# Routing ten of sixteen groups in pairs, under a loosened order, in a fused tokenizer, attention and mixture-of-experts kernel

## The chip, the cores and the metric

One core of a Trainium2 chip runs the kernel. The metric is the device time of one execution in microseconds. The runs are whole executions; the profile is of one execution on its own.

## What is computed

A batch of 128 elements goes through three stages. B stands for the 128 elements, S for 128 image tokens and 77 text tokens, 205 in all.

```python
# tokenizer, x: (B, 128, 64, 3); every layernorm runs over the last axes
h = relu(conv2d(layernorm(x), conv1_w));  h = relu(conv2d(layernorm(h), conv2_w))
h = relu(conv2d(layernorm(h), conv3_w))                      # 256 channels
res = layernorm(concat([h[:, :128], h[:, 128:]], axis=2)) @ out_w + out_b
h = concat([res, txt], axis=1)                               # (B, 205, 64)
# gated linear attention, a scan over the 205 tokens, with residual
M = f * M + i * outer(v, k);  n = f * n + i * k;  out = sigmoid(o) * (M q / max(|n q|, 1e-6))
h = h + out / rms(out) * norm_scale
# two of 16 experts for every token, with residual and a last layernorm
y = layernorm(h);  w = softmax(top2(y @ gate_w + gate_b))
moe = sum over the two experts e: w_e * (relu(y @ w1[e] + b1[e]) @ w2[e] + b2[e])
return h + layernorm(y + moe) * gamma + beta
```

## The kernel before

The 128 elements are 16 groups of 8 (1640 tokens each). One program per engine is written by hand, in order; nothing is rescheduled. A loop over "turns" pipelines the groups: in turn t the first two convolutions of group t, the third of group t-1, the front part of the attention of t-2 (projections f, i, k, v, q, o, scores, masks) and its back part for t-3 (combine, residual, norm2, token rows and router logits) run side by side on PE (matmul), ACT (roots, copies, projections' results), DVE (norms, masks, closings) and POOL (low parts of the convolutions' inputs, `low`, and the indirect DMAs).

The experts follow behind. DVE chooses the two experts for every token of a segment (`choose`, l. 881, `assign`, l. 913), POOL scatters the token rows into slots sorted by expert (`scatter`, l. 1418), PE works the slots off, POOL gathers the results back to token order (`gather`, l. 1431), and DVE closes a chunk of 13 columns with weights, layernorm and residual (`close_first`, l. 952, `close_last`, l. 970). A segment (l. 29) is a number of groups that are routed together. A slot has four tiles of 128 rows, each tile of one expert. As each of the 16 experts may leave a tile partly empty, one group needs 11 slots, and two together would need 17. A column of 128 tokens takes two indirect DMAs each way, one for each of its experts.

PE works in steps. A step (`expert_steps`, l. 1574) is the hidden product of a slot q (l. 1587), the transposes of slot q+1's x tile (l. 1592) and the result product of slot q-1 (l. 1598). A turn of PE has 12 places, one after each part of its program, at which steps may stand. `plan` (l. 45 to 165) fills a table of them, and from it the places at which SP issues the loads of x tiles (l. 632), the loads of a slot's weights (`load_experts`, l. 546 to 557: the expert's number is read from a table of tiles, one load for each of the four tiles) and the stores of results (l. 639). The same table lists what POOL moves in the four gaps A, B, C, D of its turn (26, 20, 6 and 0 indirect DMAs while convolutions run, 26 in each later), and where chunks are closed: at pass 0 or 1 of a turn. A segment is open to PE from the place at which `open_from` puts it, after its scatter: place 6 for gap A, the next turn's start for B and C. The loads of the rows to be scattered (`load_rows`, l. 614) wait for the scatter of the segment before; SP issues them at `ROWS_AT` (l. 655).

`SIZES = (1,) * 16`: all groups are segments of their own, 176 slots, 196 steps and 23 turns. Weights have four rooms in a ring (`WRING`), and eight more for late segments, made from the convolutions' buffers (`MORE`). The gathered rows have one room, `got`; a gather waits until the chunk before it has been added (`chunk_added`). The lines of the plan that set the steps at one place (NG is 16), the opening, and the wait for the room of the gathered rows:

```python
SIZES = (1,) * 16
...
for _ in range(3 if t >= NG + 3 else 2 if t >= NG and 6 <= here % PLACES < 9 else 1):
...
open_from[s.no] = t * PLACES + (6 if t < NG + 3 else 3, 12, 12, 14)[gap]
...
if c and closed_at.get(c - 1, (99, 0)) > (t, gap):
    break
```

Lines that the change and the steps of the prediction touch: `norm_gains` (l. 759 to 763), the combine (l. 851 to 860), `bias_results` (l. 950), the closings (l. 952 to 977), `evict` (l. 1228 to 1250), `low` (l. 1373 to 1377), the projections on PE (l. 1511).

## Time and profile before

| | |
|---|---|
| median of 3 runs | 2263.46 us (2259.12 to 2264.54) |
| profiled execution | 2256.79 us, span 2255.0 us |
| PE busy | 1833.1 us, 81% |
| DVE busy | 1389.9 us, 62% |
| ACT busy | 1224.9 us, 54% |
| POOL busy | 1107.1 us, 49% |
| mean granted TensorE clock | 0.849 |
| indirect DMAs on POOL | 416 scatters (mean 1149 ns), 416 gathers (mean 981 ns) |

A turn begins with its first conv1 matmul: turn 3 at 239.2, 4 at 328.5, 5 at 420.4, 6 at 538.3, 8 at 775.0, 16 at 1717.3, 17 at about 1813, 18 at about 1924. The last group is chosen at 2014.45. The table is to be read by stage, since the shares are means over parts with very different limits; the rows further below do so.

### The profile page before, as it was taken

To read this page: it belongs to the slowest core of one execution; us is meant where nothing else is said; L and a number is where in the kernel's file an instruction comes from. 1 tells how busy PE (TensorE), PEld (TensorE's weight loads), DVE (VectorE), ACT (ScalarE), POOL (GpSimd) and SP (SyncE) were. 2 spreads that over 40 slices of the span, in tenths; PEclk is the share of its full clock that TensorE was granted. 3 is DMA by queue.
4 is the path that set the end of the run, shared out by engine and by line. 5 is a ranking of instruction groups with operands and counts; after the bars stand their busy time and mean duration, and the time that the engine had idled before them with its cause. 6 is when DMAs were issued, how large, how long until landed. Compare 5 with 4: busy or idle time off the path is not lost. (4 is left out here: it accounts for less than half of the span.)

```text
span 2255.0 us, 33125 instructions
## 1 busy us (share of the span) xinstructions
PE 1833.1 (81%) x9872; PEld 1076.4 (48%) x9872; DVE 1389.9 (62%) x3080; ACT 1224.9 (54%) x2741; POOL 1107.1 (49%) x1035
## 2 busy tenths in 40 slices
PE   4688989899989999999999999989999976544610
PEld 1234444455555555555555555555555545334510
DVE  3345576657776869585959596868776573560024
ACT  2345576566666756575758475657565754232310
POOL 2110122525756657475746464747464764367144
PEclk9899999799989999989999999999997966575555
DMA  4000011234434444354434444444444555446421
GB/s 155 15 17 17 1 44 31 77 91 109 135 104 134 117 116 133 101 138 111 132 106 125 119 124 114 134 112 126 104 123 109 162 133 150 118 109 189 119 62 45
DMA packets 330963, 234.59 MB, mean 104 GB/s; under 512 B 122848, under 2 KB 315232, under 8 KB 330656
## 3 DMA queue, kind: packets, MB, share of 16 engines
q1 hardware_dynamic: 297824, 199.75, 31.9%
q0 software_dynamic: 26624, 26.93, 4.7%
q10 hardware_dynamic: 6336, 5.79, 0.9%
q8 instruction: 79, 1.29, 0.2%
q14 instruction: 100, 0.82, 0.1%
HBM read 169.67 MB, written 62.66 MB: 103 GB/s over the span
## 5 line engine op out<-in xcount | busy, mean ns | idle before, releaser
L1487 PE MATMUL conv_bank<-act,w_hi 128*128 128x512 f16 x2400 | 746.3, 393 | 60.6 <-POOL act L1377 43.9
L1429 POOL DMA_INDIRECT xs_dram<-rows,slot x416 | 477.9, 1149 | 138.9 <-issue 122.7
L1443 POOL DMA_INDIRECT got<-es_dram,slot x416 | 408.1, 981 | 255.3 <-issue 123.9
L1377 POOL TENSOR_TENSOR act<-full,act 128x512 f16<-128x512 f32 x128 | 174.3, 1387 | 678.2 <-ACT act L1103 678.2
L1487 PE MATMUL conv_bank<-act,w_lo 128*128 128x512 f16 x1200 | 469.5, 391 | 0.0
L1487 PEld LDWEIGHTS conv_bank<-act,w_hi 128*128 128x128 f16 x2400 | 236.5, 100 | 371.1 <-issue 109.8
L1239 ACT ACTIVATE xT<-double 128x256 f32<-128x256 f32 x176 | 66.4, 377 | 312.6 <-PE double L1598 237.0
L1487 PEld LDWEIGHTS conv_bank<-act,w_lo 128*128 128x128 f16 x1200 | 119.9, 100 | 155.0 <-issue 17.3
L1587 PE MATMUL double<-xT,expert 64*128 64x128 f32 x1216 | 126.6, 334 | 79.3 <-DVE arena L860 31.4
L1598 PE MATMUL double<-expert,hid 128*128 128x64 f32 x1216 | 182.7, 302 | 4.1 <-ACT hid L1243 4.1
L1598 PEld LDWEIGHTS double<-expert,hid 128*128 128x128 f32 x1216 | 177.3, 224 | 8.0 <-issue 3.9
L1243 ACT ACTIVATE hid<-double,expert 128x128 f32<-128x128 f32 x608 | 172.1, 371 | 9.5 <-issue 9.5
L950 DVE TENSOR_TENSOR o_tile<-o_tile,expert 128x256 f32<-128x256 f32 x152 | 68.5, 451 | 173.0 <-ACT o_tile L1248 172.5
L1587 PEld LDWEIGHTS double<-xT,expert 64*128 64x128 f32 x1216 | 94.3, 216 | 140.2 <-issue 91.2
L1116 ACT ACTIVATE x_room<-conv_bank,cb 128x512 f32<-128x512 f32 x48 | 33.0, 687 | 212.3 <-PE conv_bank L1487 212.3
L1096 ACT ACTIVATE x_room<-x_room,shift,rstd 128x192 f32<-128x192 f32 x256 | 128.7, 606 | 6.7 <-DVE shift L757 6.7
L1592 PE MATMUL double<-ident,x_tile 128*128 128x128 f32 x352 | 91.0, 348 | 42.9 <-DMA x_tile<-xs_dram 42.9
L762 DVE TENSOR_TENSOR full<-h,gam 128x1024 f32<-128x1024 f32 x32 | 39.2, 1225 | 124.7 <-ACT h L1096 124.1
L745 DVE BATCH_NORM_STATS2 stats<-x_room 128x6 f32<-128x192 f32 x256 | 77.0, 373 | 62.5 <-ACT x_room L1116 52.3
L1096 ACT ACTIVATE h<-h,shift,rstd 128x128 f32<-128x128 f32 x256 | 101.9, 493 | 0.2 <-DVE shift L757 0.2
L1103 ACT ACTIVATE act<-full 128x512 f16<-128x512 f32 x128 | 72.0, 626 | 46.1 <-DVE full L763 46.1
L763 DVE TENSOR_TENSOR full<-full,bet 128x1536 f32<-128x1536 f32 (+1 forms) x64 | 95.5, 1491 | 2.2
(259 smaller groups left out, 3383.3 us busy)
## 6 DMA issues: line engine op xcount, KB each, us to landing
expert<-in_experts SPq DMA_DIRECT2D x596, 128.5 KB
x_tile<-xs_dram SPq DMA_DIRECT2D x176, 128.0 KB
es_dram<-o_tile SPq DMA_DIRECT2D x176, 128.0 KB
x_room<-in_x SPq DMA_DIRECT2D x16, 768.0 KB, 4.5
stream<-tok_dram SPq DMA_DIRECT2D x16, 768.0 KB
tok_dram<-tm SPq DMA_DIRECT2D x16, 576.0 KB
xs_dram<-rows,slot POOLq DMA_INDIRECT x416
got<-es_dram,slot POOLq DMA_INDIRECT x416
```

The source lines that it names most:

```text
L745: last = dve.bn_stats(stats[k][:, b, :], source(k, b))
L763: dve.tensor_tensor(full_of(k), full_of(k), gains(k, bet), ALU.add).then_inc(norm_ready[k], 1)
L1096: last = act.activation(source(k, b), source(k, b), ACT.Identity, bias=shift[:, k, b:b + 1], scale=rstd[k][:, b:b + 1])
L1103: last = act.activation(halves(k, 0)[:, b], full_of(k)[:, b], ACT.Copy)
L1243: last = act.activation(hid[hidden % 2][:, n, :], tile[:, n % 2, 128 * (n // 2):128 * (n // 2) + 128], ACT.Relu, bias=experts[WHICH[hidden ...
L1377: last = pool.tensor_tensor(halves(k, 1)[:, w], full_of(k)[:, w], halves(k, 0)[:, w], ALU.subtract)
L1429: pool.indirect_dma_start(xs_dram[s.no % XR], bass.IndirectOffsetOnAxis(ap=slot[0:p, s.no % GR, m, col:col + 1], axis=0), rows[0:p, rows_a ...
L1443: pool.indirect_dma_start(got[0:p, col - first, m, :], None, es_dram[s.no % ER][0:s.slots * QR], bass.IndirectOffsetOnAxis(ap=slot[0:p, s. ...
L1487: mm = pe.matmul(dst, wt[k][:, o:o + T], src[:, half, w_in, :, kh:kh + J], start=(n == 0), stop=(n == last_n))
L1587: mm = pe.matmul(tile[:, n % 2, at_:at_ + 128], wt[q, n, 0:128], xT[q, at_:at_ + 128], start=True, stop=True)
L1592: mm = pe.transpose(tile[:, 1, 256 + 128 * n:384 + 128 * n], x_tiles[turned_ % XRING][:, 2 * n:2 * n + 2, :].rearrange("p n f -> p (n f)") ...
L1598: mm = pe.matmul(tile[:, 0, 256 + 64 * n:320 + 64 * n], hid[result % 2][:, n, :], experts[WHICH[result]][:, n, 128:192], start=True, stop= ...
```

## The change

Sixteen segments become eleven: `SIZES = (2,) * 5 + (1,) * 6`. A pair has 26 columns and 17 slots; 151 slots and 161 steps remain (5 x 17 + 6 x 11 slots), and the program has 24 turns. The steps of turns 5 to 15 fall from 132 to 85, those of turns 16 to 18 rise from 39 to 45, and those after turn 18 from 25 to 31. What stands in the diff with it:

- In the plan: from turn 19 on two steps a place instead of three; in turns 16 to 18 two at places 6, 8 and 9; a gap A of the last turns opens at the next turn. The weights of the late segments are placed one by one, and part of those of the last turns go half to ACT's queue (`SHARED`).
- Rooms: the weights' ring has 7 late rooms instead of 8; `y_square` moves into the norm's room `full[0]`, which is no weights' room any more (before squaring, DVE waits until ACT has read it). `got` becomes two rooms; the second lies in `st`, free after the last attention, and is used from turn 20. A gather waits for the closing of the last chunk in the same room only.
- The loosened order: on DVE `norm_gains(2)` moves behind the first combine, and the normalizer ahead of a result's bias and a mask; on ACT `evict(t, 7)` moves ahead of the inputs and the k projection; on PE step place 7 moves ahead of conv3's second half; on SP the loading of a chunk's stream may move behind a store, and the last group's save and logit loads go from SP's to ACT's queue.

```diff
-                for _ in range(3 if t >= NG + 3 else 2 if t >= NG and 6 <= here % PLACES < 9 else 1):
+                for _ in range(2 if NG <= t < NG + 3 and here % PLACES in (6, 8, 9) or t >= NG + 3 else 1):
...
-                            open_from[s.no] = t * PLACES + (6 if t < NG + 3 else 3, 12, 12, 14)[gap]
+                            open_from[s.no] = t * PLACES + (6 if t < NG + 3 else 12, 12, 12, 14)[gap]
...
-                        if c and closed_at.get(c - 1, (99, 0)) > (t, gap):
+                        if c not in buffer:
+                            buffer[c] = 1 if (t, gap) >= (NG + 4, 0) and c and buffer[c - 1] == 0 else 0
+                        if any(closed_at.get(z, (99, 0)) > (t, gap) for z in buffer if z < c and buffer[z] == buffer[c]):
                             break
...
-            first = 7 if routed < NG + 2 else 11 if routed < NG + 3 else 0
-            weight = after(None, routed * PLACES + first + (q - seg_of_slot[q].slot0) // 3)
+            weight = after(None, routed * PLACES + (6 if routed < NG + 3 else 0) + q - seg_of_slot[q].slot0)
...
-            if routed >= NG + 2:
+            if weight[0] >= (NG + 2) * PLACES + 9:
                 act_weights.setdefault(weight[0], []).append(q)
...
-WRING, MORE = 4, 8
-SIZES = (1,) * 16
+WRING, MORE = 4, 7
+SIZES = (2,) * 5 + (1,) * 6
...
-        XR, ER, GR = 3, 6, 8
+        XR, ER, GR = 3, 6, 6
...
-        got = sb("got", [128, CH, 2, D_])
+        got = [sb("got", [128, CH, 2, D_])[:, :, :, :],
+               st[:, :, :].rearrange("p b s -> p (b s)")[:, 0:CH * 2 * D_].rearrange("p (c k f) -> p c k f", k=2, f=D_)]
...
-        y_square = sb("y_square", [128, CH, D_])
+        y_square = full[0][:, 0:CH * D_].rearrange("p (c f) -> p c f", f=D_)
...
-                if s.width == WMAX:
+                if s.width == WMIN:
                     c.link(dve.tensor_tensor_scan(wide[0][:, 0:w * E], rank_mask[:, :, :].rearrange("p e t -> p (e t)"), wide[3][:, 0:w * E],
                                                   0.0, ALU.mult, ALU.add))
                 else:
...
+                wait(dve, norm_lo_ready[0], min(t + 1, NG))
+                wait(dve, norm_lo_ready[2], min(t, NG))
                 c.link(dve.tensor_tensor(square, y, y, ALU.mult))
...
                     norm_shift(2, t - 1)
-                    norm_gains(2, t - 1, norm_lo_ready[0], t + 1 if on(t) else NG)
                 if on(t - 3):
                     combine(t - 3, 0)
                 bias_results(t, 0)
+                if on(t - 1):
+                    norm_gains(2, t - 1, norm_lo_ready[0], t + 1 if on(t) else NG)
...
+                if on(t - 2):
+                    normalizer(t - 2)
                 bias_results(t, 10)
                 if on(t - 2):
                     mask(t - 2, 2)
-                    normalizer(t - 2)
...
                     forget(t - 2)
+                evict(t, 7)
+                if on(t - 2):
                     inputs(t - 2)
...
-                evict(t, 7)
                 if on(t - 3):
                     turned_copy(t - 3)
+                if t == NG + 2:
+                    save(act, NG - 1)
+                    for s in SEGS:
+                        if s.routed - 1 == t:
+                            load_segment(act, s)
...
-                if lo == first and c:
-                    pool.wait_ge(chunk_added, c)
+                z = max((z for z in range(c) if BUFFER[z] == BUFFER[c]), default=None)
+                if lo == first and z is not None:
+                    pool.wait_ge(chunk_added, z + 1)
+                if lo == first and BUFFER[c]:
+                    pool.wait_ge(filled["hacc"], 2 * NG)
...
+                expert_steps(t, 7)
                 if on(t - 1):
                     conv(3, t - 1, 1)
-                expert_steps(t, 7)
```

What this moves is shown at three places. First POOL, turn 6. L1377 and L1395 are `low`, L1429 and L1448 a scatter, L1443 and L1465 a gather; `act` and `res` are the convolutions' inputs. Before:

```order
L1377 TENSOR_TENSOR act<-full,act 128x8x64 [waits conv_done3,hi_ready2]
L1377 TENSOR_TENSOR act<-full,act 128x8x64
L1443 DMA got<-es_dram,slot 128x64 [waits expert_result_stored2,expert_result_stored3,expert_result_stored1,expert_result_stored0]
L1443 DMA got<-es_dram,slot 128x64 x23
L1443 DMA got<-es_dram,slot 104x64 x2
L1377 TENSOR_TENSOR act<-full,act 128x8x64 [waits conv_done2,hi_ready1]
```

And now:

```order
L1395 TENSOR_TENSOR act<-full,act 128x8x64 [waits conv_done3,hi_ready2]
L1395 TENSOR_TENSOR act<-full,act 128x8x64
L1448 DMA xs_dram<-rows,slot 8704x64 x26
L1395 TENSOR_TENSOR act<-full,act 128x8x64 [waits conv_done2,hi_ready1]
```

Between low of conv3's input and low of conv2's stands the second half of a pair's scatter, in place of the gather of a single group.

Then SP in turn 9, where the next pair's rows are loaded (`rows`, L625; L560 and L561 are the weights, L638 the x tile):

```order
L625 DMA rows<-tok_dram 128x25x64 [waits rows_scattered1]
L625 DMA rows<-tok_dram 80x64
L560 TENSOR_LOAD tile_expert [waits expert_result_ready,tile_experts_made]
L560 ISA x2
L561 ISA
L561 DMA expert<-in_experts 128x257
...
L638 DMA x_tile<-xs_dram 128x256 [waits x_tile_turned,rows_scattered1]
```

Before, the row loads stood at the end of a turn, ahead of the next turn's first x tile:

```order
L619 DMA rows<-tok_dram 128x12x64 [waits rows_scattered0]
L619 DMA rows<-tok_dram 104x64
L632 DMA x_tile<-xs_dram 128x256 [waits x_tile_turned,rows_scattered1]
```

Now the row loads and four weight loads stand between the end of the scatter and the first x tile of the same segment.

Last, POOL behind the last scatter, before:

```order
L1429 DMA xs_dram<-rows,slot 5632x64 [waits rows_loaded1,slots_made,x_tile_turned]
L1429 DMA xs_dram<-rows,slot 5632x64 x25
L1443 DMA got<-es_dram,slot 128x64 [waits expert_result_stored3,expert_result_stored2,chunk_added,expert_result_stored1,expert_result_stored0]
L1443 DMA got<-es_dram,slot 128x64 x23
L1443 DMA got<-es_dram,slot 104x64 x2
```

(three such gathers stand there in all, each with its wait). And now:

```order
L1448 DMA xs_dram<-rows,slot 8704x64 [waits rows_loaded0,slots_made,x_tile_turned]
L1448 DMA xs_dram<-rows,slot 8704x64 x25
L1465 DMA got<-es_dram,slot 128x64 [waits expert_result_stored3,expert_result_stored2,chunk_added,expert_result_stored1,expert_result_stored0]
L1465 DMA got<-es_dram,slot 128x64 x23
L1465 DMA got<-es_dram,slot 104x64 x2
...
L1465 DMA st<-es_dram,slot 128x64 [waits expert_result_stored3,expert_result_stored2,filled_hacc,expert_result_stored1,expert_result_stored0]
L1465 DMA st<-es_dram,slot 128x64 x23
L1465 DMA st<-es_dram,slot 104x64 x2
```

Six gathers follow the scatter now, in the rooms `got`, `got`, `st`, `got`, `st`, `got`.

## Rows read from the trace of the kernel before

**Rows 1.** windows by turn: us, busy us (xcount) by engine, granted clock, DMA share, GB/s

```profile
239.20:328.50 89.30, 82.72 (x417) 42.38 (x416) 54.94 (x118) 57.34 (x103) 14.18 (x10) 0.96 0.11 28
775.00:893.70 118.70, 110.85 (x620) 64.13 (x618) 86.84 (x191) 75.68 (x173) 70.42 (x63) 0.91 0.44 119
1717.30:1813.00 95.70, 82.21 (x455) 52.57 (x454) 60.99 (x152) 60.78 (x139) 57.74 (x56) 0.80 0.50 135
1924.00:2014.50 90.50, 48.32 (x295) 33.67 (x294) 48.13 (x104) 30.46 (x92) 48.98 (x48) 0.65 0.46 118
2014.50:2160.00 145.50, 78.04 (x400) 68.08 (x400) 23.48 (x73) 37.68 (x133) 53.63 (x56) 0.50 0.48 137
```

**Rows 2.** timeline of PE, turn 8, one step: start, us, engine, line, operation

```profile
815.15 0.72 PE L1587 MATMUL double<-xT,expert 64*128 64x128 f32 x8
816.91 0.59 PE L1487 MATMUL conv_bank<-act,w_hi 128*128 128x512 f16 x2
```

**Rows 3.** timeline of PE in the tail, two steps

```profile
2127.28 1.23 PE L1587 MATMUL double<-xT,act 64*128 64x128 f32 x8 [0.60 <-issue]
2131.32 1.23 PE L1587 MATMUL double<-xT,act 64*128 64x128 f32 x8 [0.60 <-issue]
```

**Rows 4.** PE's waits, turn 8: for whom, us in total, times, longest

```profile
PE double L1587 <- DVE arena L860: 3.1, 1, 3.1
PE double L1565 <- ACT o_tile L1248: 2.1, 1, 2.1
```

**Rows 5.** PE's waits, turn 3

```profile
PE double L1522 <- DVE st L830: 6.0, 1, 6.0
```

**Rows 6.** timeline of PE at the first opening, turn 5

```profile
430.89 0.66 PE L1592 MATMUL double<-ident,x_tile 128*128 128x128 f32 x2 [3.75 <-DMA x_tile<-xs_dram]
```

**Rows 7.** timelines of POOL and PE, turn 4 (starts at 328.5)

```profile
345.35 2.35 POOL L1377 TENSOR_TENSOR act<-full,act 128x512 f16<-128x512 f32 x2 [10.71 <-ACT act L1103]
...
373.26 1.54 PE L1511 MATMUL double<-arena,w_proj_f 128*128 128x410 f32 x4
```

**Rows 8.** POOL by line, turn 8: busy us, mean ns, idle before

```profile
L1429 POOL DMA_INDIRECT xs_dram<-rows,slot x27 | 32.1, 1188 | 8.0 <-issue 8.0
```

**Rows 9.** timeline, tail: last choice, gather 14, last indirect DMA

```profile
2014.45 0.37 DVE L886 TENSOR_TENSOR wide<-wide,gate_bias 128x208 f32<-128x208 f32 x1
...
2163.40 0.95 POOL L1443 DMA_INDIRECT got<-es_dram,slot  x1 [69.54 <-DVE stream L961]
...
2235.06 0.98 POOL L1443 DMA_INDIRECT got<-es_dram,slot  x1 [0.31 <-issue]
```

**Rows 10.** timeline: last scatter of segment 14 and the transposes after it

```profile
2018.51 0.99 POOL L1429 DMA_INDIRECT xs_dram<-rows,slot  x1 [0.30 <-issue]
...
2022.86 0.66 PE L1592 MATMUL double<-ident,x_tile 128*128 128x128 f32 x2 [0.70 <-DMA x_tile<-xs_dram]
```

**Rows 11.** timeline of SP's DMA issues, turns 17 and 18

```profile
1848.23 3.68 SPq L557 DMA_DIRECT2D expert<-in_experts  x4
...
1853.69 3.67 SPq L557 DMA_DIRECT2D expert<-in_experts  x4
...
1941.32 1.36 SPq L619 DMA_DIRECT2D rows<-tok_dram  x2
```

**Rows 12.** windows behind two waits of PE, turns 3 and 5

```profile
315.00:328.00 13.00, 10.93 (x46) 5.45 (x47) 12.76 (x25) 5.99 (x15) 6.33 (x3) 0.76 0.01 2
430.90:455.00 24.10, 24.10 (x113) 13.06 (x114) 10.85 (x25) 12.36 (x27) 2.27 (x2) 0.51 0.33 96
```

**Rows 13.** timeline of PE, turn 16 (starts at 1717.3)

```profile
1768.88 1.60 PE L1511 MATMUL double<-arena,w_proj_f 128*128 128x410 f32 x4
```

**Rows 14.** SP's waits, turn 16

```profile
SPq L639 <- DVE o_tile L950: 22.1, 4, 11.1
SPq L551 <- DVE o_tile L950: 3.0, 1, 3.0
```

**Rows 15.** PE's waits after the last choice

```profile
PE double L1572 <- DVE counts L905: 20.8, 1, 20.8
```

More of the change, by code:

```diff
@@ L162, in plan @@
         results.setdefault(out_place[q], []).append(q)
+    shared = {q for qs in act_weights.values() for q in qs}
     moved = {k: [(kind, q) for _, kind, q in sorted(v)] for k, v in moved.items()}
     places = (at_place, moved, act_weights, results)
-    return segs, chunks, seg_of_slot, steps, places, moves, closes, (buffer, before, shared_slot), open_from, t
-WRING, MORE = 4, 8
-SIZES = (1,) * 16
+    return segs, chunks, seg_of_slot, steps, places, moves, closes, (which, before, shared), buffer, open_from, t
+WRING, MORE = 4, 7
+SIZES = (2,) * 5 + (1,) * 6
 PATTERNS = 12 + len(set(SIZES))
@@ L295, in build @@
         wide = [sb(f"wide{k}", [128, WMAX * E]) for k in range(4)]
-        top, other, which, row = (sb(n, [128, WMAX]) for n in ("top", "other", "which", "row"))
+        top, other, which = (sb(n, [128, WMAX]) for n in ("top", "other", "which"))
+        row = which
         row_i, high_i, tile_i = (sb(n, [128, WMAX], I32) for n in ("row_i", "high_i", "tile_i"))
@@ L306, in build @@
         experts = [sb(f"expert{k}", [128, 4, 257])[:, :, :] for k in range(WRING)]
-        for room in (*full, x_room):
+        for room in (full[1], x_room):
             experts.append(room[:, 0:4 * 257].rearrange("p (n f) -> p n f", n=4))
@@ L509, in gathered @@
         def gathered(c):
-            return 32 * sum(hi - lo for _, lo, hi in CHUNKS[:c + 1])
+            return 32 * sum(CHUNKS[z][2] - CHUNKS[z][1] for z in range(c + 1) if BUFFER[z] == BUFFER[c])
         def pieces(s, lo, hi):
@@ L677, in _ @@
                     expert_rows(t, k)
-                if (t, 1) in CLOSE:
+                if (t, 1) in CLOSE and (t, 0) not in CLOSE:
                     load_stream(CLOSE[t, 1])
```

71 lines of the change are left out of this document (37 added, 34 removed).

## The prediction

> **What bounds the kernel now.** I read the windows by turn first, then PE's waits and timeline in single turns, and last POOL, SP and the tail. In a full turn (turn 8, 118.70 us) PE is busy for 110.85 us at a granted clock of 0.91 [rows 1]: PE's own work, 7.9 us of waiting, and 10.7 us lost at the lower clock level of 1.2 GHz (0.09 of the time: the loss is the share by which the granted clock is below 1). The reader is to see that the rows after 1717 differ: PE falls to 82, 48 and 78 us of 96, 91 and 146, at clocks of 0.80, 0.65 and 0.50. There work arrives late, and the engine stands.
>
> So one expert step (a slot's hidden product, the next one's transposes, the last one's result) has two prices. In turn 8 a step's start and the conv behind it stand 816.91 - 815.15 = 1.76 us apart [rows 2]; in the tail two starts stand 2131.32 - 2127.28 = 4.04 us apart [rows 3].
>
> A turn without steps, waits and clock loss: turn 3 gives 89.30 - 6.6 idle - 0.04 x 89.3 = 79.1 us, turn 8 gives 118.70 - 7.9 - 10.7 - 12 x 1.77 = 78.9 [rows 1]. I take 79.4 + 1.77 n for n steps, a little above both, because a wait and the half clock partly fall together.
>
> **The body, turns 4 to 15.** It runs from 328.5 to 1717.3 [rows 1], 1389 us, with 132 steps: 12 x 79.4 + 132 x 1.77 = 1186, so 202 us are waits and half clock. A pair needs 17 slots where two single groups need 22, and the first routing starts later, so the same twelve turns hold 0, 0, 6, 12, 1, 6, 12, 12, 6, 6, 12, 12 steps: 85 in all, and 47 x 1.77 = **-83 us**.
>
> What becomes of the 202? The loosened order takes away two of turn 8's waits [rows 4]: PE's 3.1 us for DVE's combine, which stood behind the two layernorm products at the turn's start, and 2.1 us for ACT's result copy, which stood behind close_root. Two others stay or come: the masks for the scores, up to the 6.0 us of turn 3 [rows 5], and place 7, whose step now stands ahead of conv3 and so meets ACT while it still reads f; I take 2 us, a wait of the size of those taken away. With the clock's loss in proportion I put the four full turns (7, 11, 14, 15) at 10.5 us each instead of 18, 42 in all; turns 4 and 5 at 23 together; turns 8 and 12, which have few steps to cover a chunk's closing and the masks, at 18 each, 36.
>
> Openings are the new cost. Before, a segment opens at the start of a turn, and the first time PE stands 3.75 us for the x tile [rows 6]. With pairs of 26 columns the second half of a scatter falls into gap A of POOL's turn, and the plan opens the slots at place 6 of the same turn. POOL comes to gap A only after the turn's low(2): 345.35 + 2.35 is 19.2 us into turn 4. PE's f projection, right behind place 6, begins at 373.26, 44.7 us in, where no steps stand before it [rows 7]. A scatter costs 1188 ns beside DVE's work [rows 8] and 0.30 us of gap, an indirect DMA in the tail 0.98 and 0.31 [rows 9]: 1.29 to 1.49, and I take 1.38 where all 26 are scatters. So the scatter ends 19.2 + 35.9 = 55.1 us in. From the last scatter to PE's first transpose 3.4 us pass (2018.51 + 0.99 to 2022.86 [rows 10]): PE, which runs in order, stands until 58.5, that is 13.8 us. In turns 9 and 13, where 20 gathers and 6 scatters make 34.3 us, SP stands for the scatter too, then loads the next pair's rows (1.36 us [rows 11]) and issues a slot's weights (4.5 us, below) before the x tile: 19.2 + 34.3 + 5.9 + 3.4 = 62.8, or 18 us of waiting, of which I count 17. Turn 10 has six steps before the place and waits 4.
>
> For the clock an opening costs between 12 us, the 24.1 us at 0.51 behind the wait of turn 5, and 3.1 us, the 13 us at 0.76 behind turn 3's wait of 6.0 us [rows 12]; I take 4.5, nearer to turn 3, since long dense matmuls (f, i, k, conv3) follow here too. Turn 6 then is at 19; turns 9 and 13 have the mask wait and its clock besides (6.0 + 3.1), 30.5 each; turn 10 is at 14 with 5.5 for its other waits. Together 94. The sum is 42 + 23 + 36 + 94 = 195 against 202, **-7**, and the body gains **about 90**. If the full turns keep their 18 us and each opening loses 12 us of clock, it gains 50 (or less); if the openings cost nothing at all, 160.
>
> At this place a page can be weighed. The row shows a scatter at 1188 ns beside DVE's work against 0.98 us for an indirect DMA in the tail. The Trainium skill, "SBUF — State Buffer", section "SBUF: two separate sides", says that DMAs issued from GpSimd get no descriptors written while VectorE runs an operation that holds both ports of a shared pair; it names copies among these. By that rule a scatter that meets DVE's copies would stand for their length, and by it alone an opening could come later than 55 us in; the row's mean over 27 scatters already holds what there is of it, 0.2 us each.
>
> **Turn 16 to the choice of the last group**, from 1717.3 to 2014.45, 297 us. The place-6 opening is here too (on turn 4's clock 62.8 us in, against f at 1768.88, 51.6 us in, [rows 13]), a wait of some 11 to 13 us. The longer chain is SP's. A slot's weights are four loads at addresses read from a table: 1853.69 - 1848.23 = 5.46 us from one slot to the next with a tile load and a store between, about 4.5 without them [rows 11]. Up to the logits of the last group SP must now issue the weights of 45 slots (14, 22 and 9 in the three turns), before 33.5: 11.5 x 4.5 = 52 us more, of which SP's waits in turn 16, 22.1 + 3.0 [rows 14], can take 25. That leaves +27. Three more steps stand ahead of closing 9, and this ahead of the choice on DVE: 3 x 5.46 = +16. Sum **+43**. If those three fit into time in which PE stands anyway, it is +27; at 5.46 per slot, +54. The save and the logit loads of the last group go to ACT's queue; I cost them at nothing, since ACT is busy for 30 of turn 18's 90.5 us [rows 1].
>
> **The tail**, from the choice at 2014.45 to the end at 2255, 240.5 us [rows 9]. Now gather 14 starts at 2163.40, after idling for a closing, and the last indirect DMA at 2235.06 stands 20 us before the end. With the change turns 19 and 20 hold 18 and 13 steps, two at a place. Gather 11 needs the room that closing 10 leaves, and that stands behind 24 steps: 20.8 us for the counts [rows 15] and 24 x 4.04 make 118 us after the choice. Five chunks are left to gather then, 26 x 1.27 = 33 us each; the second gather room spares POOL the closings between them: 118 + 165 + 20 = 303, less some overlap of the first step with the counts, **+60**. If POOL never idled after the last scatter's start, 14 us behind the choice, it were 14 + 7 x 33 + 20 = 265, **+24**; at 4.6 us a step, **+75**.
>
> What else moves costs nothing by itself. The choice of a pair has 16 scans instead of one, and y_square waits for the norm's room, both on DVE, which is busy for 86.84 of turn 8's 118.70 us; the new memset on POOL stands before its first work. Should DVE fill up, the masks would be late first, and that is in the 18 us of turns 8 and 12.
>
> **Sum.** -90 + 43 + 60 = +13, with the rounding of the terms +12. The profiled execution took 2256.8; the median of the runs stands 6.7 us (0.3%) above it. On the median's scale: 2263.5 + 12 = **2275**. The forecast's own range is 2245 to 2305: a low tail and kind openings at one end, 5.46 us a slot and 4.6 a step at the other.
>
> **Rivals.** (1) *The openings are swallowed.* It decides at 42 us: a scatter that ends by then costs PE nothing. For it: 26 moves are only 25 us of busy time, and POOL could start earlier if low(2) comes earlier in the loosened order. Against it: the gap of 0.30 us stands in every row. The body then has 67 us less (94 becomes 27), turn 16 some 16 less: 2275 - 83 = **2192**, faster.
>
> (2) *The clock stays low behind each opening.* Five openings (turns 6, 9, 10, 13, 16) at 12 us instead of 4.5 add 37.5: **2313**, slower. It decides from a wait of about 4 us, turn 5's. For it: that was the same wait, for the same kind of tile, and 24.1 us at 0.51 followed. Against it: turn 3, with the longer wait and the shorter loss. The Trainium skill, "TensorE: Matmul & The Clock Gate", section "HAM oscillation — how this bites in real kernels", says that waits for data between bursts of matmuls throw the engine back to half rate each time, and that half of the throttled time is lost; by that each opening pays turn 5's price. The trace of turn 5 agrees with it (12 us of 24.1 lost).
>
> (3) *No change.* The three steps before the choice go into time in which PE stands anyway (it is busy for 48 of turn 18's 90.5 us): 2275 - 16 = **2259**.
>
> That the change does not do what it says is no case here: the 161 steps and their places stand in its order.
>
> **Chances.** Forecast 0.43, (1) 0.27, (2) 0.17, (3) 0.13. About 0.3% (7 us) is what a measurement of this kernel can tell from no change. Faster by more: all of (1), a fifth of the forecast's case, a sixth of (3): 0.38. Within it: the most of (3) and a little of the forecast: 0.12. Slower: 0.50. Both signs hold much, so the range reaches from the middle of (1)'s case, 2200, to the upper part of (2)'s, 2320.
>
> **What would show it.** Right: waits of 4 to 17 us for the x tile before f in turns 6, 9, 10 and 13; turn 7 near 107 us; the last choice near 1967, and the end about 300 us behind it with five gathers in a row. Wrong: no such waits, and turns 6 and 9 below 100 us (rival 1); some 20 us at 0.5 behind each of them (rival 2); a choice before 1945 would put SP's term to nothing, and an end 260 us behind the choice the tail's.

## The result and the profile after

The changed kernel takes 2335.43 us in the median (2329.26 to 2338.74), the kernel before 2264.0 us in the same runs: a ratio of 1.0317, 95% interval 1.0291 to 1.0343. It is slower by 72 us; 12 were forecast, and the time lies outside the range. The profiled span is 2333.5 us against 2255.0, with 161 steps as planned. All medians here are of executions at the chip's usual clock; one execution of all those below, 2345.29 us with the rows loaded later, ran in a slower state and is left out.

The span falls into three stages that both kernels have. The marks are the first conv1 matmul of turns 4 and 15, DVE's first instruction of the last choice, and the end (us):

| | turns 4 to 14 | turn 15 to the last choice | tail |
|---|---|---|---|
| before | 1273.1 | 412.9 | 240.5 |
| forecast | 1187 | 451 | 301 |
| after | 1193.3 | 496.3 | 314.4 |

The forecast's row is 1298 us for turns 4 to 15 less the 111 of turn 15, and that with 297 + 43. One by one, turns 4 to 14 took 88.9, 94.6, 111.3, 110.7, 105.5, 121.6, 104.7, 115.3, 106.4, 121.0 and 113.4 us; the forecast had, for instance, 109, 111 and 120.5 for turns 6, 7 and 9. Windows of after follow: turns 6, 9 and 15, then the stretch from 1640 to the end (us, busy us and count of PE, PEld, DVE, ACT, POOL, granted clock, DMA share, GB/s), beside [rows 1].

```profile
513.00:624.30 111.30, 99.26 (x500) 52.58 (x501) 55.23 (x115) 65.94 (x130) 46.34 (x42) 0.88 0.27 70
840.50:962.10 121.60, 94.66 (x506) 51.62 (x504) 89.66 (x192) 66.41 (x134) 77.36 (x65) 0.87 0.32 83
1522.80:1640.00 117.20, 103.05 (x561) 59.73 (x558) 70.36 (x164) 62.38 (x141) 59.76 (x55) 0.85 0.46 120
1640.00:1760.00 120.00, 87.83 (x478) 55.68 (x476) 58.71 (x147) 62.02 (x145) 74.38 (x70) 0.77 0.43 113
1760.00:1870.00 110.00, 87.69 (x444) 63.47 (x443) 63.78 (x137) 58.66 (x142) 78.31 (x72) 0.63 0.59 158
1870.00:2019.10 149.10, 88.43 (x485) 68.79 (x483) 61.45 (x127) 50.54 (x148) 52.24 (x52) 0.60 0.59 161
2019.10:2160.00 140.90, 99.78 (x514) 88.03 (x514) 36.77 (x91) 48.38 (x171) 66.94 (x69) 0.50 0.54 149
2160.00:2333.50 173.50, 0.00 (x0) 0.00 (x0) 62.02 (x60) 2.61 (x10) 120.10 (x113) 0.50 0.26 59
```

What the reader is to see: the clock falls to 0.77, 0.63 and 0.60 in the rows from 1640 to 2019, though PE is busy for 88 of 120, 110 and 149 us. And the last row, 173.5 us, has no matmul at all; POOL and DVE do nearly all the work in it. Before, that stretch was 95 us.

The forecast openings are there. PE's first transposes behind each opening, with the wait in brackets (turns 6, 9, 13, 15, 16), beside [rows 6]:

```profile
576.58 0.66 PE L1614 MATMUL double<-ident,x_tile 128*128 128x128 f32 x2 [8.21 <-DMA x_tile<-xs_dram]
...
908.48 0.66 PE L1614 MATMUL double<-ident,x_tile 128*128 128x128 f32 x2 [23.07 <-DMA x_tile<-xs_dram]
...
1356.33 0.66 PE L1614 MATMUL double<-ident,x_tile 128*128 128x128 f32 x2 [15.25 <-DMA x_tile<-xs_dram]
...
1540.70 0.66 PE L1614 MATMUL double<-ident,x_tile 128*128 128x128 f32 x2 [11.20 <-DMA x_tile<-xs_dram]
...
1724.41 0.66 PE L1614 MATMUL double<-ident,x_tile 128*128 128x128 f32 x2 [24.24 <-DMA x_tile<-xs_dram]
```

Forecast were 13.8, 17, 17 and (turn 16) 11 to 13 us, and 4 in turn 10, which had none. Turn 15's 11.2 us were not forecast, and turn 16's are twice as long. SP's waits in turn 9, and from 1500 to 1640, name what stands ahead of the tile: L625, the loading of the next segment's rows, which waits for the scatter of the one before.

```profile
SPq L625 <- DMA xs_dram<-rows,slot: 71.9, 1, 71.9
...
SPq L625 <- DMA xs_dram<-rows,slot: 22.7, 1, 22.7
```

Then the stretch from 1760 to the choice. PE's waits there, and one piece of the timelines of SP and PE, beside [rows 11]:

```profile
PE double L1609 <- DMA expert<-in_experts: 45.1, 16, 7.2
```

```profile
1884.41 3.67 SPq L561 DMA_DIRECT2D expert<-in_experts  x4
1888.12 0.43 SPq L638 DMA_DIRECT2D x_tile<-xs_dram  x1
1888.60 0.43 SPq L645 DMA_DIRECT2D es_dram<-o_tile  x1
1889.85 3.64 SPq L561 DMA_DIRECT2D expert<-in_experts  x4
...
1890.02 1.23 PE L1609 MATMUL double<-xT,expert 64*128 64x128 f32 x8 [7.22 <-DMA expert<-in_experts]
```

SP issues one slot's weights at 1884.41 and the next at 1889.85, 5.44 us later, with nothing between them but a tile load and a store; PE has stood 7.22 us for a slot's weights when it begins at 1890.02. That is the chain that the forecast had.

In the tail POOL stands 39.3 us for closing 10 and starts gather 11 at 2137.97, 118.9 us after the choice (forecast: 118), beside [rows 9].

```profile
2137.97 0.96 POOL L1465 DMA_INDIRECT got<-es_dram,slot  x1 [39.30 <-DVE stream L969]
```

```profile
L1465 POOL DMA_INDIRECT got<-es_dram,slot x104 | 106.1, 1020 | 70.7 <-DVE stream L969 39.3 <-issue 31.4
L1465 POOL DMA_INDIRECT st<-es_dram,slot x52 | 55.9, 1074 | 15.9 <-issue 15.9
```

Five chunks then follow one another. The means, 1020 and 1074 ns, are the first surprise: two of the tail's gathers before the change took 0.95 and 0.98 us [rows 9], and all 78 of them 971 ns in the mean.

### The profile page after: what moved, and what is told of

It is laid out like the page before. It is cut to its first block, busy times and chain, and to the rows that moved or that the text cites. A ratio compares the mean times of both kernels' runs of the same rounds, so it can differ in the third digit from the quotient of the medians.

```text
span 2333.5 us, 31040 instructions
## 1 busy us (share of the span) xinstructions
PE 1781.8 (76%) x9402; PEld 1042.6 (45%) x9402; DVE 1341.9 (58%) x2885; ACT 1189.1 (51%) x2586; POOL 1134.7 (49%) x1038
## 4 chain that ended last, share of the span: by engine, by line
issue 29%; POOL 26%; PE 21%; DVE 10%; SPq 6%; ACT 4%; DMA 2%; ACTq 0%; POOLq 0%; DVEq 0%
POOL got L1465 10%; PE conv_bank L1509 9%; POOL xs_dram L1448 8%; POOL act L1395 5%; PE double L1620 3%; SPq L560 3%; PE double L1609 3%; POOL st L1465 2%; SPq L561 2%; PE double L1533 2%; PE double L1614 1%; DVE stats L753 1%; DVE full L770 1%; POOL res L1395 1%; ACT x_room L1108 1%
## 5 line engine op out<-in xcount | busy, mean ns | idle before, releaser
L1509 PE MATMUL conv_bank<-act,w_hi 128*128 128x512 f16 x2400 | 744.9, 393 | 61.9 <-POOL act L1395 45.1
L1448 POOL DMA_INDIRECT xs_dram<-rows,slot x416 | 474.4, 1140 | 192.1 <-issue 144.4
L1395 POOL TENSOR_TENSOR act<-full,act 128x512 f16<-128x512 f32 x128 | 178.0, 1416 | 734.2 <-ACT act L1115 734.1
L1465 POOL DMA_INDIRECT got<-es_dram,slot x364 | 376.3, 1034 | 185.9 <-issue 107.2
L1251 ACT ACTIVATE xT<-double 128x256 f32<-128x256 f32 x151 | 57.6, 382 | 326.5 <-PE double L1620 249.2
L1609 PE MATMUL double<-xT,expert 64*128 64x128 f32 x1040 | 112.2, 343 | 74.9 <-DMA expert<-in_experts 45.1
L1620 PE MATMUL double<-expert,hid 128*128 128x64 f32 x1040 | 161.7, 310 | 3.7 <-ACT hid L1255 3.7
L958 DVE TENSOR_TENSOR o_tile<-o_tile,expert 128x256 f32<-128x256 f32 x130 | 60.9, 469 | 177.4 <-ACT o_tile L1260 176.7
L1620 PEld LDWEIGHTS double<-expert,hid 128*128 128x128 f32 x1040 | 158.4, 232 | 5.5 <-issue 4.3
L1255 ACT ACTIVATE hid<-double,expert 128x128 f32<-128x128 f32 x520 | 148.0, 374 | 5.0 <-issue 5.0
L1614 PE MATMUL double<-ident,x_tile 128*128 128x128 f32 x302 | 81.4, 359 | 89.4 <-DMA x_tile<-xs_dram 89.4
L1609 PEld LDWEIGHTS double<-xT,expert 64*128 64x128 f32 x1040 | 84.3, 224 | 127.8 <-issue 99.1
L1101 ACT ACTIVATE y_rstd<-y_var,eps 128x13 f32<-128x13 f32 x16 | 4.9, 306 | 197.4 <-DVE y_var L977 197.4
```

What stands on the lines that cost most here:

```text
L1255: last = act.activation(hid[hidden % 2][:, n, :], tile[:, n % 2, 128 * (n // 2):128 * (n // 2) + 128], ACT.Relu, bias=experts[WHICH[hidden ...
L1395: last = pool.tensor_tensor(halves(k, 1)[:, w], full_of(k)[:, w], halves(k, 0)[:, w], ALU.subtract)
L1448: pool.indirect_dma_start(xs_dram[s.no % XR], bass.IndirectOffsetOnAxis(ap=slot[0:p, s.no % GR, m, col:col + 1], axis=0), rows[0:p, rows_a ...
L1465: pool.indirect_dma_start(got[BUFFER[c]][0:p, col - first, m, :], None, es_dram[s.no % ER][0:s.slots * QR], bass.IndirectOffsetOnAxis(ap=s ...
L1509: mm = pe.matmul(dst, wt[k][:, o:o + T], src[:, half, w_in, :, kh:kh + J], start=(n == 0), stop=(n == last_n))
L1609: mm = pe.matmul(tile[:, n % 2, at_:at_ + 128], wt[q, n, 0:128], xT[q, at_:at_ + 128], start=True, stop=True)
```

## The experiments

Stages are read from one profiled execution of each run. Where an edit can only act behind a stage, that stage still moved by up to 8 us, so a stage is known to some 8 us. The kernel before was measured again beside each set of runs, between 2259.0 and 2264.0 us; a difference of medians from two sets is known to some 5 us.

Two theories stood against each other. The first: the loss is a **backlog**. Pairs are routed a turn later, nothing makes that turn up again, and so more steps and more chunks' gathers lie in the late stage, where each costs more. The second: the loss is **in the openings and in SP's queue**, that is, in waits that the pairs cause one by one. A third was that the **loosened order** or the late placing is itself slower.

**All groups single under the new order.**

```diff
-SIZES = (2,) * 5 + (1,) * 6
+SIZES = (1,) * 16
```

> The loosened order, the second gather room and the new placing of late steps and weights alone: all sixteen groups are routed singly again (176 slots, 197 steps, 22 turns). If the pairs are what costs, this is back at the kernel before or a little under it: the body of turns 5 to 15 loses only the combine's wait of 3.1 us and the result copy's of 2.1 us a turn and wins 2 us at place 7, some 10 x 3 to 5 us, so 2210 to 2265. If the loosened order or the late placing itself costs, it stands near the changed kernel, above 2300.

Measured: 2141.84 us, ratio 0.948 (0.9463 to 0.9496). It beats both kernels, by 118 us the one before. The third theory falls: the order and the placing gain, and the pairs cost 194 us on top of them. By stages: 1237.5, 390.2 and 188.0 us. The pairs win 44 us in turns 4 to 14, for 47 steps less, and lose 106 and 126 in the other two. Turn 10 and the tail of the all-single kernel:

```profile
1000.00:1111.80 111.80, 103.36 (x616) 60.50 (x615) 88.74 (x191) 75.17 (x170) 72.48 (x62) 0.95 0.46 127
1952.70:2140.70 188.00, 78.18 (x400) 68.10 (x400) 58.63 (x108) 39.23 (x139) 104.87 (x105) 0.50 0.43 119
```

**The order taken back, the rest kept.** What was moved within a turn is put back: two pieces on DVE, one on ACT and one on PE. Of the four, the first on DVE and the one on PE are shown:

```diff
                     norm_shift(2, t - 1)
+                    norm_gains(2, t - 1, norm_lo_ready[0], t + 1 if on(t) else NG)
                 if on(t - 3):
                     combine(t - 3, 0)
                 bias_results(t, 0)
-                if on(t - 1):
-                    norm_gains(2, t - 1, norm_lo_ready[0], t + 1 if on(t) else NG)
...
-                expert_steps(t, 7)
                 if on(t - 1):
                     conv(3, t - 1, 1)
+                expert_steps(t, 7)
```

> All groups single, with the order of DVE, ACT and PE inside a turn put back as before (layernorm products ahead of the combine, the normalizer behind the mask, the result copy of place 7 behind close_root, step 7 behind conv3); what is left of the change is the placing of late steps and weights, SP's and ACT's queues and the rooms. If the 5.7 us a turn come from the order, turns 7 to 14 are back at 117 to 119 us and the whole is 2142 + 60 to 75 = 2200 to 2217. If the placing makes the whole gain, 2142 to 2160.

Measured: 2195.35 us, 0.9711 (0.9695 to 0.9727). So the order is worth 53 us and the placing with the rooms 66. PE's waits in turn 9, first with the old order, then with the new one:

```profile
PE double L1606 <- DVE arena L868: 3.1, 1, 3.1
PE double L1584 <- ACT o_tile L1258: 2.1, 1, 2.1
PE double L1541 <- DVE st L838: 2.0, 1, 2.0
```

```profile
PE double L1544 <- DVE st L838: 5.5, 1, 5.5
PE double L1609 <- ACT arena L1180: 2.4, 1, 2.4
```

The waits for the combine and for the result copy are gone; the masks' wait has grown from 2.0 to 5.5 us, and place 7 waits 2.4 us (2 were taken). The tail stays at 186.8 us, so the placing gains its time there: 54 us of tail against before.

**One pair only.**

```diff
-SIZES = (2,) * 5 + (1,) * 6
+SIZES = (2,) + (1,) * 14
```

> The change with one pair and fourteen single groups (171 slots, 183 steps, 14 fewer than with all groups single). If the loss is a backlog, which one pair starts and which cannot be made up because POOL's gaps hold 52 indirect DMAs a turn, just one group's, then the tail has five chunks to gather as the plan says (three with single groups), the late openings at place 6 stay until turn 16, and the whole is 2230 to 2290, over 90 us slower than all single. If the loss goes with the number of pairs (wide routing, wide openings), it is 2142 + 190/5, or less: 2150 to 2190.

Measured: 2250.08 us, 0.9943 (0.9924 to 0.9963). One pair, which saves 14 steps, costs 108 us against all single: more than half of what five pairs cost. That speaks against a cost per pair, and for the backlog. It does not part the backlog from the openings, since with one pair the openings at place 6 stay until turn 16 too: of the 108 us the tail has 71, the middle stage 59, and the body gives 24 back.

**Three pairs.** `SIZES = (2,) * 3 + (1,) * 10`.

> The change with three pairs and ten single groups (161 slots, 168 steps). Turns 5 to 15 hold 97 steps instead of 85, turns 16 to 18 hold 45 as in the change, and 26 stand behind turn 18 instead of 31. If the backlog of late steps costs (4 us and more each instead of 1.77), the body is 21 us longer and the tail 20 to 25 us shorter, and the wait at the start of turn 15 goes: 2310 to 2335. If the openings at place 6 cost most, it is longer than the change, since turns 12, 13, 14, 15 and 16 all open at place 6: 2350 or more.

Measured: 2282.2 us, 1.0097 (1.008 to 1.0115), faster than either theory had it. Its stages show why: the middle one takes 451.4 us, as with one pair (449.2), 45 less than with five. The waits of turns 15 and 16 are not there. The tail goes by chunks left to gather: 3 with all single, 188.0 us; 5 with one pair, 258.9; 6 with three pairs, 295.3; 6 and five more steps with five pairs, 314.4. From 3 to 6 chunks that is 35 to 36 us a chunk.

**More room in POOL's gaps**, to make the backlog up, with five pairs and with two:

```diff
-                room = (26, 20, 6, 0)[gap] if t < NG else 26
+                room = 26
```

> The change, five pairs, with the plan's room in every gap of POOL's turn at 26 indirect DMAs (before 26, 20, 6 and 0), 104 a turn in place of 52. The openings move to places 0 and 2, turns 16 to 18 hold 43 steps instead of 45, 26 steps instead of 31 and four chunks instead of six are left behind turn 18, and the program has 23 turns. By the backlog theory 2190 to 2250. If the extra moves between the last convolution inputs make PE wait for POOL as long as they win, or if the pairs cost otherwise, above 2300.

> Two pairs and twelve single groups with the same wide gaps: 166 slots, 178 steps, 22 turns, and from turn 9 on the plan of the all-single kernel, with nothing left over behind turn 18 (three chunks, 26 steps). By the backlog theory the tail is that of all single groups, the body has 19 steps less, so 2142 less 0 to 35 us: 2107 to 2142. If a pair costs by itself (choice, openings, the move of the closings), 2150 to 2220.

Measured: 2511.05 us (1.1102) and 2513.09 us (1.1112): both far off what was expected. The tail of two pairs is 197.1 us, as the backlog theory says, but the body has lost more than that. PE's waits over the whole run with two pairs:

```profile
PE double L1518 <- POOL res L1395: 226.2, 9, 27.2
PE double L1614 <- DMA x_tile<-xs_dram: 82.1, 8, 32.1
```

In nine turns PE stands up to 27 us for `res`, which POOL makes (low of conv3's output) behind gap C. The small rooms in C and D are there because PE's next turn begins with what POOL makes behind them. So 26 moves in each gap are more than POOL can do there without holding up PE, and with 52 a turn, one group's, a turn that is lost stays lost. A smaller widening, of one gap alone, was not run.

**Openings at the next turn's start.**

```diff
-                            open_from[s.no] = t * PLACES + (6 if t < NG + 3 else 12, 12, 12, 14)[gap]
+                            open_from[s.no] = t * PLACES + (12, 12, 12, 14)[gap]
```

> The change with segments that open at the start of the next turn where they opened at place 6 (163 steps; turns 7, 9, 11, 13, 15 and 16 open at place 0). PE's waits for the x tile at place 6, 8.2, 23.1, 15.3 and 24.2 us in turns 6, 9, 13 and 16 of the changed kernel, go, and the clock they lose. If each opening is paid in full, the body of turns 4 to 14 comes 50 to 65 us earlier for the same steps, less 3 steps more and the place lost: 30 to 50 us. If opening later only moves the wait (to turns 15 and 16, and into the backlog), the total stays within 15 us of 2335.

Measured: 2307.58 us, 1.0227 (1.0182 to 1.0273), 28 us less than the change, short of the 30 to 50. The four executions spread from 2298.58 to 2318.45 us, so the gain is anything from 17 to 37 us; the profile is of one at 2298.59. In it the body does not gain at all (1209.4 us with three steps more): turns 9, 11 and 13 are at 139, 131 and 131 us, and PE waits there for products of ACT and DVE at steps that now stand elsewhere (8.2 us for the f products, 5.4 us for the token rows in turn 9); that was followed no further. It is the middle stage that gains, 449.0 us.

**Rows loaded later.** SP loads the next segment's rows three places later, behind the first tiles of the segment that opens.

```diff
-                ROWS_AT.setdefault(max(PLACES * s.routed - 1, OPEN_FROM[z.no] - 2 if z else 0), []).append(s)
+                ROWS_AT.setdefault(max(PLACES * s.routed - 1, OPEN_FROM[z.no] + 1 if z else 0), []).append(s)
```

> The change with SP's loading of the next pair's rows moved three places later, behind the first x tiles of the opening segment. If SP's standing for the scatter ahead of the weights is a part of the waits of 23.1, 15.3 and 24.2 us in turns 9, 13 and 16, each becomes 5 to 7 us shorter, with the clock 15 to 30 us in all: 2305 to 2322. If the scatter's end alone sets the tile, within 6 us of 2335.

Measured: 2291.71 us, 1.0151 (1.0126 to 1.0176), 44 us less, more than expected. Turn 9's wait became

```profile
PE double L1614 <- DMA x_tile<-xs_dram: 14.8, 1, 14.8
```

from 23.1, turn 13 went from 121.0 to 113.9 us, and turn 15's wait went altogether, with the clock behind it.

**Half of the weights on ACT's queue from turn 16 on** (the condition `weight[0] >= (NG + 2) * PLACES + 9` becomes `>= NG * PLACES`, for earlier slots too).

> The change, with half of every slot's weight loads on ACT's queue from turn 16 on (in the change only from place 9 of turn 18). If SP's issuing is what makes PE wait 48 us for weights between turn 16 and the last choice, that choice comes 25 to 45 us earlier and the whole is 2290 to 2310. If the wait is the landing of the data or the four weight rooms, or if ACT's own issues delay its copies by as much, it stays within 10 us of 2335.

Measured: 2333.08 us, 1.0329 (1.0311 to 1.0346), no gain. PE's waits for weights fell from 45.1 to 15.1 us between 1760 and 2019. Half of that came back as waits for ACT's products, which grew from 6.6 to 21.2 us, and some 8 us as other waits; in the profiled execution the middle stage is 9 us shorter, and in the median nothing is left of it. PE's waits follow, and then one of ACT's that carries the name of its issuing:

```profile
PE double L1611 <- DMA expert<-in_experts: 15.1, 4, 5.6
PE double L1581 <- ACT arena L1188: 5.8, 1, 5.8
PE double L1611 <- ACT arena L1182: 4.5, 1, 4.5
PE double L1611 <- ACT arena L1195: 3.5, 1, 3.5
```

```profile
ACT arena L1195 <- issue: 7.1, 1, 7.1
```

By itself it left open whether SP's issuing costs anything. So the issuing was taken away:

**One load per slot.** The weights of a slot come by one DMA of fixed address, so it leaves out which expert a tile belongs to. All of them are issued by SP, none by ACT, behind the same waits as before; the bytes are the same.

```diff
-            for n in tiles:
-                j = 4 * (q - s.slot0) + n
-                e = eng.value_load(tile_expert[j:j + 1, s.no % GR:s.no % GR + 1], min_val=0, max_val=E - 1)
-                eng.dma_start(experts[r][:, n, :], a["experts"][bass.ds(e * 128, 128)]).then_inc(expert_loaded[r], 16)
+            eng.dma_start(experts[r], a["experts"][0:512].rearrange("(n p) f -> p n f", p=128)).then_inc(expert_loaded[r], 16)
```

> The change, with the four weight loads of a slot replaced by one load of the first four experts' weights: the same bytes and the same rooms, but no expert number is read and SP issues one DMA instead of four, nothing on ACT's queue. It leaves out which expert a tile belongs to, so that the result is another one. If SP's issuing sets the time from turn 16 to the last choice, PE's wait of 45 us for weights falls under 10 and the choice comes 30 to 45 us earlier, 2285 to 2305 in all. If not (as the half shares on ACT's queue suggest, which took the wait away and gave nothing), it stays within 10 us of the change.

Measured: 2280.89 us, 1.0093 (1.0075 to 1.0112), 54 us less; 42 of them in the middle stage. The wait for weights, from 1760 to the choice, is

```profile
PE double L1604 <- DMA expert<-in_experts: 9.6, 4, 4.1
```

SP, which stood 61 us from 1640 to the choice in the change, stands 213 us there now, most of it for DVE's results: it has time to spare. So SP's issuing, with the reading of the expert's number, is a cost, and with the half shares ACT's issuing had taken the place of about half of it.

> All groups single under the loosened order, with the weights of a slot loaded by one DMA of fixed address (it leaves out which expert a tile belongs to). If SP's issuing costs the pairs 54 us because 45 steps instead of 39 fall into turns 16 to 18, it costs little here, where PE waits 11.5 us for weights in all: 2125 to 2142. If it costs each step wherever it stands, 2080 to 2100.

Measured: the same with all groups single, 2118.89 us, 0.9364 (0.9343 to 0.9385): 23 us less, between the two ranges. So issuing costs there too, but less than half of what it costs the pairs; and of the 23 us only 4 lie in the middle stage (386.0 us against 390.2), where the pairs have 42.

**The second gather room one turn earlier.** In `plan`, `(t, gap) >= (NG + 4, 0)` becomes `(NG + 3, 0)`.

> The change, with the second gather room in use one turn earlier, from turn 19: the gather of segment 6 (chunk 11) then goes to the second room and does not wait for closing 10. If the tail is set by POOL's chain of gathers behind closing 10, POOL's idle time of 39.3 us before it goes, and the end comes 30 to 39 us earlier: 2296 to 2306. If the last steps or closings set the end, 2330 to 2336.

Measured: 2299.69 us, 1.0181 (1.0164 to 1.0198), 36 us less, as expected. Of the 39.3 us that POOL stood for a closing, 7.2 are left:

```profile
L1465 POOL DMA_INDIRECT got<-es_dram,slot x78 | 78.9, 1012 | 30.4 <-issue 23.2 <-DVE stream L969 7.2
```

> All groups single under the loosened order, with the second gather room from turn 19 on. If POOL's wait of 19.9 us for closing 13 is on the path, as the pairs' 39 us was, the end comes 10 to 20 us earlier: 2122 to 2132. If the results of the last steps are not stored any sooner, it stays at 2142.

> All groups single under the loosened order, with one gather room as in the kernel before. It tells how much of the 120 us that this order gains is the second room: with one room the last gather waits for closing 14, so 2142 + 12 to 20 us if the room is worth a closing, 2142 if the last closing hides it anyway, 2190 if it holds up the steps too.

Measured, with all groups single: 2137.05 us (0.9445, 0.9429 to 0.9461) with the room earlier, 2140.77 (0.9469, 0.9453 to 0.9485) with one room only. The first is 5 us below 2141.84, which the intervals only just part, and short of the 10 to 20 that were expected; the second cannot be told from it. A room helps where five gathers stand in a row, and little or nothing where two do.

**Mendings together.**

> The change with both mendings at once: rows loaded three places later (alone 41 us less) and the second gather room one turn earlier (alone 35 us less). One lies before the last choice, the other behind it. If the two are separate stages, they add: 2335 - 76 = 2259, between 2250 and 2268, no slower than the kernel before. If the one takes the other's place, 2275 to 2295.

Measured: 2261.73 us, 1.001 (0.9993 to 1.0026). They add up: 74 us of 79. The change with these two is as fast as the kernel before.

> The same, and the weights of a slot loaded by one DMA of fixed address, which leaves out which expert a tile belongs to (alone 54 us less). If SP's issuing from turn 16 on is a cost of its own, 2259 - 40 to 54 = 2205 to 2220, and what is left to the all-single kernel's 2142 is the backlog itself, 60 to 80 us. If SP's issuing cost only because of the rows that it stood for, 2240 to 2260.

Measured: 2228.31 us, 0.9853 (0.9836 to 0.9869), between the two ranges: 33 us less than without the single loads; 54 alone. So the two mendings overlap by some 20 us, 11 of them in the middle stage: that much of SP's cost was the rows it stood for. Against the all-single kernel 86 us are left, and against the one with the same single loads (2118.89) 109, not 60 to 80. With stages of 1178.5, 441.7 and 278.1 us against 1227.1, 386.0 and 179.5, it is 49 us won in the body and 56 and 99 us lost behind it. The 99 of the tail are the backlog: three more chunks, and 28 slots instead of 22. The 56 of the middle stage are not late steps alone. PE is busy there for 17 us more (337.2 against 319.9, with 55 slots' hidden products instead of 44), and these waits make up most of the rest, first with the pairs, then with all single:

```profile
PE double L1513 <- POOL res L1390: 20.4, 2, 16.9
PE double L1609 <- DMA x_tile<-xs_dram: 18.6, 1, 18.6
PE double L1604 <- DMA expert<-in_experts: 17.2, 6, 5.0
```

```profile
PE double L1513 <- POOL res L1390: 2.5, 1, 2.5
PE double L1609 <- DMA x_tile<-xs_dram: 10.7, 3, 8.7
PE double L1604 <- DMA expert<-in_experts: 2.1, 1, 2.1
```

The first is `res` again: the plan has POOL do 78 moves in turn 16 where the single groups have 52. From before 1690 until 1751.0 POOL scatters with 0.3 us between two, then makes `res`, and PE has stood 16.94 us for it:

```profile
1751.03 2.28 POOL L1390 TENSOR_TENSOR res<-full,res 128x512 f16<-128x512 f32 x2
...
1753.37 1.89 PE L1513 MATMUL double<-ident,res 128*128 128x128 f16 x16 [16.94 <-POOL res L1390]
```

So a part of these 56 us comes of making the backlog up in POOL's gaps, and a part is the opening and the weights; no run takes them apart.

## Why the prediction was wrong

**The body: right.** Forecast were 86 us less for turns 4 to 14, measured 80. 47 steps, their price of 1.77 us and the sum of the openings (waits of 46.5 us in turns 6, 9 and 13, 51.8 forecast with turn 10) hold. That the sum is so near is in part luck: turn 10, without its wait, came 10 us below its forecast, and turns 8 and 11 came 6 and 4 us above theirs.

**Turn 15 to the choice: the term that failed**, +38 forecast (+43, and -5 for turn 15), +83 measured. The step was "The longer chain is SP's": I took PE's opening wait and SP's issuing as two ways to the same end, of which the longer counts. They are one queue. SP, which has too much to issue, also stands for a scatter at the rows' load (22.7 us between 1500 and 1640), and while it stands it issues neither tiles nor weights. The runs show both prices, and that they add for the most part: 24 us of the middle stage for the rows' place, and 31 more for the single loads. More than half of these 55 us is PE's own work at a lower clock, a term that the forecast put at nothing in this stage. The same 1957 matmul records of the middle stage, in the change and with the rows later and single loads:

```profile
1522.80:2019.10 496.30, 367.00 (x1957) 247.66 (x1954) 254.32 (x573) 233.60 (x573) 264.69 (x249) 0.71 0.52 139
...
1507.20:1948.90 441.70, 337.24 (x1957) 228.28 (x1955) 253.19 (x574) 232.49 (x574) 262.17 (x248) 0.77 0.56 153
```

PE is busy for 30 us more in the first, at a granted clock of 0.71 against 0.77; the other 25 us are waits. What is left, 441.7 us, is still 29 us above the 412.9 before. PE does eleven steps more in it (55 hidden products against 44); the forecast priced three of them, at 16 us, and the others only by SP's issuing. No run splits these 29. Turn 15, an opening at a turn's start, was a full turn at 10.5 us for me; its wait of 11.2 us, gone with the rows' place, and its clock are a part of this.

**The tail: right in its mechanism, 14 us short.** Gather 11 began 118.9 us after the choice, forecast 118. The five chunks behind it took longer: their gathers take 1.04 us in the mean in `got` (78 of them) and 1.07 in `st` (52), and not 0.97: 78 x 0.07 + 52 x 0.10 = 11 us. The rest is the overlap that I took off, some 2 us, and the start 1 us later. The mean hides how it comes about. In a closing of the tail (DVE's first instruction of it, then two gathers) it is:

```profile
2208.68 1.89 DVE L966 TENSOR_TENSOR st<-st,gate 128x1664 f32<-128x1664 f32 x1 [22.56 <-DMA st<-es_dram,slot]
...
2208.79 2.61 POOL L1465 DMA_INDIRECT got<-es_dram,slot  x1 [0.30 <-issue]
...
2211.71 0.95 POOL L1465 DMA_INDIRECT got<-es_dram,slot  x1 [0.30 <-issue]
```

In each of the last closings in which POOL still gathers, three gathers take 1.7 to 2.6 us, and the others keep to 0.95.

**The rivals.** Swallowed openings (0.27) did not come. The clock's rival did not decide either, though in turn 15 it came: 0.50 for 23 us behind a wait of 11.2 us, as in turn 5. Behind turn 9's wait of 23.1 us the clock was low for a few us only. The windows below are those of turn 9, then those behind the openings of turns 6, 13 and 16, and last the one of turn 15:

```profile
908.40:915.00 6.60, 6.52 (x16) 3.46 (x17) 0.00 (x0) 4.97 (x8) 3.65 (x4) 0.70 0.76 241
915.00:922.00 7.00, 7.00 (x39) 3.47 (x40) 2.72 (x6) 5.57 (x10) 5.48 (x6) 1.00 0.36 98
...
576.50:600.00 23.50, 23.42 (x116) 14.35 (x117) 11.52 (x33) 18.13 (x41) 3.18 (x3) 0.90 0.44 127
1356.30:1380.00 23.70, 23.67 (x121) 14.47 (x122) 14.49 (x36) 19.41 (x45) 16.85 (x16) 0.93 0.50 150
1724.40:1750.00 25.60, 24.40 (x144) 16.89 (x145) 10.19 (x23) 15.95 (x38) 19.81 (x20) 0.86 0.52 143
1540.70:1564.00 23.30, 23.30 (x114) 13.84 (x115) 8.85 (x23) 11.28 (x27) 0.69 (x1) 0.50 0.35 95
```

So the price of 4.5 us for a place-6 opening was nearer than turn 5's 12, and high: (1 - 0.70) x 6.6 is 2 us, and the other three lost 2 to 4 us.

**What I did not see** is that the whole trade stands on the wrong stage. I compared the change with the kernel before, and credited the pairs with the body. The order alone, without any pair, gains 53 us, the placing 66; the pairs then lose 194.

## What to carry to other kernels

Batching work in a pipeline saves steps where it is cheap (1.77 us) and moves others to where it is dear (4 us a step, 36 us a chunk's gathers): count what is left over when the last input arrives, by the queue that works it off, before counting what is saved. Ask whether the queue (here POOL, 52 moves a turn) has room to make a lost turn up. And in an in-order queue that issues for several consumers, a wait placed ahead of their loads is paid by each of them; moving one such wait behind was worth 44 us.

## What the runs showed of the hardware

The granted clock behind the waits shown did not go with the wait's length. At the four openings at place 6, with f, i, k and conv3 to follow, it was 0.86 to 0.93 over the next 22 to 26 us, behind waits of 8.2 to 24.2 us (turn 9: 0.70 for 6.6 us, and 1.00 for the 7 us after it). At a turn's start, with transposes and small matmuls to follow, it was 0.51 for 24 us behind 3.75 us in the kernel before, and 0.50, the level of 1.2 GHz, for 23 us behind 11.2 us in the change. That what follows is the cause was not shown by a run of its own. The Trainium skill, "TensorE: Matmul & The Clock Gate", section "HAM oscillation — how this bites in real kernels", has the fall to half rate at a wait for data. All these rows agree on the fall; they differ in what it cost, from 2 us to some 12.

DMA issues are not free for a computing engine: half of the weights on ACT's queue took 30 us off PE's wait for weights, and about 15 of them came back as waits for ACT's products. The Trainium skill, "DMA: Bandwidth & Descriptors", section "Issuing engines are not separate DMA queues", says that a second issuing engine saves only the sequencer's time, usually small beside the transfer. Here that time was the cost: 54 us of the change's 2335 went with the single loads.

An indirect gather on POOL, 0.95 us by itself, is held up now and then by DVE. The one that began 0.11 us behind the start of a tensor_tensor of 1.89 us took 2.61 us and ended 0.83 us behind that instruction's end; two that began 0.14 and 0.16 us behind the start of one of 1.03 us took 1.70 and 1.69; one that began 0.04 us behind such a start kept to 0.95. What decides between them is open. Over the tail this raises the means to 1.02 and 1.07 us.
